# A four-block transformer chain on one core: cross attention in other tile shapes, norms on GpSimd, normalisations on ScalarE

**Profile.** The page is one execution under the profiler, slowest core; times in us unless marked ns, Lnnn a source line. Parts: engine busy times, 40 slices in busy tenths (PEclk is TensorE's granted clock), DMA queues, the critical chain, the costliest instruction groups (busy, mean ns, idle before and its releaser), DMA issues.

```text
span 634.9 us, 16358 instructions
## 1 busy us (share of the span) xinstructions
PE 564.1 (89%) x6371; PEld 401.6 (63%) x6376; DVE 552.7 (87%) x1278; ACT 414.7 (65%) x1061; POOL 238.7 (38%) x154
## 2 busy tenths in 40 slices
PE   5979789999999997999998999798989998997745
PEld 3666455588667765757756767674576786675633
DVE  3999999998888879889799978999978769999887
ACT  1435426785797696596686697697769964924724
POOL 1010342441524165173372347407326625514221
PEclk9999979999999999999999999998999999997876
DMA  9700010000300110020020020003001020000000
GB/s 311 313 2 9 2 34 18 10 4 1 84 2 2 34 28 1 1 59 3 5 54 2 3 59 3 2 2 105 2 3 34 13 57 2 2 18 1 2 18 17
DMA packets 12813, 20.92 MB, mean 33 GB/s; under 512 B 1473, under 2 KB 7873, under 8 KB 12609
## 3 DMA queue, kind: packets, MB, share of 16 engines
q1 hardware_dynamic: 12304, 19.63, 10.4%
q10 hardware_dynamic: 432, 0.25, 0.2%
HBM read 11.49 MB, written 1.05 MB: 20 GB/s over the span
## 4 chain that ended last, share of the span: by engine, by line
PE 54%; DVE 32%; issue 6%; ACT 6%; POOL 1%; DMA 1%; another core or an unknown queue 0%; DVEq 0%; SPq 0%; ACTq 0%
PE ps L715 8%; PE ps L777 6%; PE ps L698 5%; PE ps L871 4%; PE ps L846 3%; PE ps L664 3%; PE ps L805 3%; PE ps L817 3%; PE ps L790 3%; DVE rot_a L1309 3%; PE ps L835 3%; ACT probs_l L990 2%; PE ps L824 2%; DVE newton L1300 2%; DVE rot_a L1296 2%
## 5 line engine op out<-in xcount | busy, mean ns | idle before, releaser
L990 ACT ACTIVATE probs_l<-ps,neg_max_l 128x128 f32<-128x128 f32 x256 | 90.9, 383 | 12.1 <-DVE neg_max_l L1317 10.7
L602 POOL TENSOR_TENSOR probs_l<-probs_l,row_sum_l 128x1024 f32<-128x1024 f32 x32 | 61.6, 1925 | 96.7 <-DVE row_sum_l L1325 96.7
L595 POOL TENSOR_TENSOR rot_a<-rot_a,rot_b 128x1024 f32<-128x1024 f32 x32 | 75.9, 2372 | 43.0 <-DVE rot_b L1297 42.5
L938 ACT ACTIVATE probsT<-ps 128x512 f32<-128x512 f32 (+1 forms) x96 | 47.6, 530 | 32.7 <-PE ps L698 32.3
L777 PE MATMUL ps<-w_qkv,hT_l 128*128 128x512 f32 x128 | 66.5, 613 | 2.1 <-DVE hT_l L1281 1.4
L927 ACT ACTIVATE probs<-probs 128x1232 f32<-128x1232 f32 x32 | 39.7, 1242 | 35.4 <-DVE probs L1163 19.1
L973 ACT ACTIVATE squares<-ps 128x512 f32<-128x512 f32 x64 | 38.5, 609 | 31.0 <-PE ps L777 16.5
L990 ACT ACTIVATION_READ_ACCUMULATOR probs_l<-ps,neg_max_l 128x1 f32 x256 | 57.0, 223 | 0.0
L698 PE MATMUL ps<-ident,probs 128*128 128x128 f32 x320 | 50.5, 287 | 5.7 <-ACT probs L927 5.5
L573 POOL TENSOR_TENSOR probs<-probs,neg_max 128x1232 f32<-128x1232 f32 x16 | 36.9, 2306 | 47.8 <-DVE neg_max L1173 47.8
L1296 DVE TENSOR_TENSOR rot_a<-ps,rot 128x512 f32<-128x512 f32 x64 | 43.7, 683 | 10.7 <-ACT squares L973 10.2
(11 more groups left out here) (156 smaller groups left out, 1376.0 us busy)
## 6 DMA issues: line engine op xcount, KB each, us to landing
v_win<-v_win SPq DMA_DIRECT2D x56, 128.0 KB, 2.4
bias_t<-score_bias SPq DMA_DIRECT2D x1, 2464.0 KB, 18.1
layer_w<-layer SPq DMA_DIRECT2D x2, 900.0 KB, 10.6
w_qkv<-wqkv SPq DMA_DIRECT2D x2, 768.0 KB, 9.3
x_res<-x SPq DMA_DIRECT2D x4, 256.0 KB, 6.3
v_flat<-value_tables SPq DMA_DIRECT2D x4, 208.0 KB, 3.0
probs_l<-rot SPq DMA_DIRECT2D x1, 768.0 KB, 6.5
out<-x_res SPq DMA_DIRECT2D x3, 256.0 KB, 2.3
```

The costliest lines, as they stand in the source:

```text
L595: g.tensor_tensor(rot_a[:, t], rot_a[:, t], rot_b[:, t % 2], ALU.add).then_inc(rot_added.sem, 1)
L602: g.tensor_tensor(w, w, row_sum_l[:, t].unsqueeze(2).to_broadcast([P, LH, P]), ALU.mult).then_inc(probs_ready.sem, 1)
L938: a(probsT[:, first * P:end * P], ps.bank(it, "PT", t, n)[:, 0:(end - first) * P], ACT.Copy).then_inc(ps.empty(it, "PT", t, n), 1)
L990: last = a(probs_l[:, t % 2, tile(hd)], ps.bank(it, "S", t, half)[:, tile(c)], ACT.Exp, bias=neg_max_l[:, t, hd:hd + 1], accum_out=row_sum ...
```

**Starting point.**

| what | value |
|---|---|
| median of 3 runs | 644.09 us (643.1 to 644.41) |
| span of the profiled execution | 634.9 us |
| TensorE busy | 564.1 us (89%) |
| VectorE (DVE) busy | 552.7 us (87%) |
| ScalarE (ACT) busy | 414.7 us (65%) |
| GpSimd (POOL) busy | 238.7 us (38%) |
| chain of waits that ended last | TensorE 54%, VectorE 32%, issue 6%, ScalarE 6%, GpSimd 1% |

**Reference program.**

```python
# x: (4, 512, 128), ctx: (4, 77, 128), all float32; LN is a layer norm without weights
x = x + cross0(LN(x), ctx)         # 16 heads of 8, 77 keys: softmax((q Wq+bq)(k Wk+bk)^T / sqrt(8)) (v Wv+bv) Wo + bo
x = x + local(LN(x))               # two layers, each:
    # q, k, v = shift(x) @ wqkv; q, k divided by their norm (8 heads of 64), scaled, rotary
    # attention in windows of 64 with the window before; x = x + o @ wo
    # h = LN(shift(x)) * g + b; a, g = split(h @ w1 + b1); x = x + (a * gelu(g)) @ w2 + b2
x = x + cross1(LN(x), ctx, bias)   # softmax((q k^T + bias) / sqrt(8)) v @ w_out, no projections of q, k, v
x = x + bitlinear(gelu(bitlinear(LN(x), w1, b1)), w2, b2)   # integer activations, ternary weights
```

**Modification.** The four score groups of a tile become one unit of TensorE, on four banks. The values of the first cross attention go into one bank, only the columns of the heads that a chunk of keys holds. The cross output takes blocks of two heads by a chunk of keys, 17 of them; each block has a column of ones beside the eight value columns of a head, so one pass gives outputs and sums. Its result lies with two heads to 32 partitions: ScalarE copies it out, TensorE transposes it for two tiles at a time, VectorE takes the reciprocals and multiplies, TensorE transposes back and ScalarE copies. The inverse norms of q and k are formed by a power on GpSimd, tile by tile, after a guard against zero on VectorE, and GpSimd multiplies them in. ScalarE applies the layer norms of the cross attentions, of the input of the local layers and of the feed-forward, by scale and offset; the offset is formed on GpSimd. The order strings of all engines and the bank turns are new; the fillers remain 130.

```diff
+HP = 2
+OG = H // HP
+CHUNK_GROUPS = [(c * P // (HP * SK), (min((c + 1) * P, H * SK) - 1) // (HP * SK) + 1) for c in range(FK)]
+PAIRS = [(g, c) for c, (first, end) in enumerate(CHUNK_GROUPS) for g in range(first, end)]
+CHUNK_PAIRS = [(PAIRS.index((first, c)), PAIRS.index((end - 1, c)) + 1) for c, (first, end) in enumerate(CHUNK_GROUPS)]
+GROUP_CHUNKS = [[c for n, c in PAIRS if n == g] for g in range(OG)]
+STRIP_STEPS = [[(g, c) for g in range(s, OG, 4) for c in GROUP_CHUNKS[g]] for s in range(4)]
+OUTPUT_STEPS = [steps[n] for n in range(max(len(steps) for steps in STRIP_STEPS)) for steps in STRIP_STEPS if n < len(steps)]
+OW = HD + 1
+TURNS = ((0, 1), (2, 3))
...
     for t in range(TILES):
-        for half in range(2):
-            yield [(("S", t, grp), 1) for grp in (2 * half, 2 * half + 1)]
+        yield [(("S", t, grp), 1) for grp in range(GROUPS)]
...
+        yield [(("VF",), 1)]
     for t in range(TILES):
         yield from ([(("PT", t, n), 1)] for n in range(len(CHUNKS)))
+        if t == TILES // 2:
+            yield [(("OX", 0), 1)]
+        yield [(("O", t), 1)]
         if t == TILES // 2 and len(parts(it)) > 1:
-            yield [(("Y", 0), 1)]
-        yield [(("O", t), 1)]
+            yield [(("OT", 0), 1)]
+    if len(parts(it)) > 1:
+        yield [(("Y", 0), 1)]
+    yield [(("OX", 1), 1)]
+    yield [(("OT", len(parts(it)) - 1), 1)]
     yield [(("Y", len(parts(it)) - 1), 1)]
...
-        inv_sum = sb("inv_sum", [P, P])
+        o_raw = sb("o_raw", [P, 2, 2, P])
+        inv_sum = sb("inv_sum", [P, 2, H])
+        o_out = oT.rearrange("p (t d) -> p t d", t=TILES)
...
+            def inverse_root(name, it, normalised):
+                pool.wait_ge(*spread_ready[name](it, 0))
+                if it.index:
+                    pool.wait_ge(*normalised(before(it)))
+                step(g.tensor_tensor(root[name][:, 0], spread[name][:, 0], minus_half[:, 0:TILES], ALU.pow))
+                g.tensor_tensor(offset[name], neg_mean[name], root[name][:, 0], ALU.mult).then_inc(root_ready[name].sem, 1)
...
                 for t in tiles:
+                    pool.wait_ge(*norms_guarded(it, t))
+                    g.tensor_tensor(inv_norm[:, t], guarded[:, t], minus_half, ALU.pow).then_inc(norms_inverted.sem, 1)
+                    yield
                     for k in halves:
                         pool.wait_ge(*ps.drained(it, "QK", t, k))
                     g.tensor_tensor(rot_a[:, t], rot_a[:, t], rot_b[:, t % 2], ALU.add).then_inc(rot_added.sem, 1)
+                    yield
+                    pool.wait_ge(*norms_inverted(it, t))
+                    pool.wait_ge(*rot_added(it, t))
+                    qk = rot_a[:, t].rearrange("p (h d) -> p h d", d=LD)
+                    g.tensor_tensor(qk, qk, inv_norm[:, t].unsqueeze(2).to_broadcast([P, 2 * LH, LD]), ALU.mult).then_inc(qk_ready.sem, 1)
...
-                    for half in halves:
-                        for grp in (2 * half, 2 * half + 1):
-                            rows = slice(32 * grp, 32 * grp + 32)
-                            to = opens(it, "S", t, grp)
-                            mm(to[:, 0:GK].rearrange("p (h k) -> p h k", h=GH), hT[rows, tile(t)], k_diag[rows, n], start=True, stop=True,
-                               tile_position=(32 * grp, 0)).then_inc(ps.fill(it, "S", t, grp), 1)
-                        yield
+                    for grp in range(GROUPS):
+                        rows = slice(32 * grp, 32 * grp + 32)
+                        to = opens(it, "S", t, grp)
+                        mm(to[:, 0:GK].rearrange("p (h k) -> p h k", h=GH), hT[rows, tile(t)], k_diag[rows, n], start=True, stop=True,
+                           tile_position=(32 * grp, 0)).then_inc(ps.fill(it, "S", t, grp), 1)
+                    yield
 
             def value_units(it):
                 st, s = it.stage, it.index % 2
                 if st == "A":
                     pe.wait_ge(*keys_loaded[s](it))
                     pe.wait_ge(v_in, 16)
-                    for n, (a, b) in enumerate(CHUNKS):
-                        to = opens(it, "VF", n)
-                        for c in range(a, b):
-                            start = c * P % SK
-                            last = mm(to[:, tile(c - a)], keys_in[:, s, start:start + P], wv, start=True, stop=True)
-                        last.then_inc(ps.fill(it, "VF", n), 1)
-                        yield
+                    to = opens(it, "VF")
+                    for c, (first, end) in enumerate(CHUNK_GROUPS):
+                        start, pairs = c * P % SK, CHUNK_PAIRS[c]
+                        last = mm(to[:, pairs[0] * HP * HD:pairs[1] * HP * HD], keys_in[:, s, start:start + P],
+                                  wv[:, first * HP * HD:end * HP * HD], start=True, stop=True)
+                    last.then_inc(ps.fill(it, "VF"), 1)
+                    yield
+
+                def turn_back(pair):
+                    for t in TURNS[pair]:
+                        pe.wait_ge(*ps.drained(it, "O", t))
+                    to = opens(it, "OX", pair)
+                    for n, t in enumerate(TURNS[pair]):
+                        for region in range(2):
+                            last = tr(to[:, tile(2 * n + region)], o_raw[:, n, region], ident)
+                    last.then_inc(ps.fill(it, "OX", pair), 1)
+
+                def turn(part):
+                    some = parts(it)[part]
+                    for pair in range(2):
+                        if TURNS[pair][0] in some:
+                            pe.wait_ge(*ps.drained(it, "OX", pair))
+                    to = opens(it, "OT", part)
+                    for t in some:
+                        last = tr(to[:, tile(t - some[0])], o_out[:, t], ident)
+                    last.then_inc(ps.fill(it, "OT", part), 1)
...
+                    if t == TILES // 2:
+                        turn_back(0)
                         yield
                     for n in range(len(CHUNKS)):
                         pe.wait_ge(*ps.drained(it, "PT", t, n))
                     if t == 0 and st == "A":
-                        for n in range(len(CHUNKS)):
-                            pe.wait_ge(*ps.drained(it, "VF", n))
+                        pe.wait_ge(*ps.drained(it, "VF"))
                     elif t == 0:
                         pe.wait_ge(*value_tables_loaded[s](it))
                     to = opens(it, "O", t)
-                    for part in range(2):
-                        of = flat_ones if part else v_flat[:, s]
-                        for i, grp, c, first, final in OUTPUT_STEPS:
-                            last = mm(to[32 * grp:32 * grp + 32, tile(part)], of[:, i], probsT[:, tile(c)],
-                                      start=first, stop=final, tile_position=(0, 32 * grp), skip_group_check=True)
+                    for grp, c in OUTPUT_STEPS:
+                        strip, region = 32 * (grp % 4), grp // 4
+                        last = mm(to[strip:strip + 32, tile(region)], v_flat[:, s, PAIRS.index((grp, c))], probsT[:, tile(c)],
+                                  start=(c == GROUP_CHUNKS[grp][0]), stop=(c == GROUP_CHUNKS[grp][-1]), tile_position=(0, strip), skip_group_check=True)
                     last.then_inc(ps.fill(it, "O", t), 1)
                     yield
+                    if t == TILES // 2 and len(parts(it)) > 1:
+                        turn(0)
+                        yield
+                if len(parts(it)) > 1:
+                    finish(0)
+                    yield
+                turn_back(1)
+                yield
+                turn(len(parts(it)) - 1)
+                yield
...
+            def normalise(name, rooted, dst, src):
+                act.wait_ge(*rooted)
+                for t in tiles:
+                    last = a(dst[:, t], src[:, t], ACT.Identity, scale=root[name][:, 0, t:t + 1], bias=offset[name][:, t:t + 1])
+                return last
...
+                def turned(part):
+                    some = parts(it)[part]
+                    cols = slice(some[0] * P, (some[-1] + 1) * P)
+                    if it.index:
+                        act.wait_ge(*ps.full(before(it), "Y", len(parts(before(it))) - 1))
+                    act.wait_ge(*ps.full(it, "OT", part))
+                    a(oT[:, cols], ps.bank(it, "OT", part)[:, 0:len(some) * P], ACT.Copy).then_inc(ps.empty(it, "OT", part), 1)
+
                 for t in tiles:
                     if t:
                         act.wait_ge(*ps.full(it, "O", t - 1))
@@ -938,9 +1017,24 @@
                         a(probsT[:, first * P:end * P], ps.bank(it, "PT", t, n)[:, 0:(end - first) * P],
                           ACT.Copy).then_inc(ps.empty(it, "PT", t, n), 1)
                         yield
+                    if t == 2:
+                        act.wait_ge(*ps.full(it, "OX", 0))
+                    elif it.index and t == 0:
+                        act.wait_ge(*ps.full(before(it), "OX", 1))
```

(188 more changed lines are left out.)

46 lines of the change are left out of this document (23 added, 23 removed), and 72 rows, old and new, of the table ORDER.

**After the run.** The edit saved 5.8% of the run time.

The kernel after takes 605.35 us (median; 602.97 to 606.81) against 643.6 us of the kernel before, a ratio of 0.9425 with a 95% interval of 0.9379 to 0.9471: 38 us less. On a second chip it was 605.88 against 639.6 us, 0.9452 (0.9400 to 0.9504). Ratios leave out executions that ran over 1.5% slower than the fastest of their kernel; medians have all of them.

A forecast was written before the change was run, and what follows sets the result against it. The prediction took TensorE to bound the kernel, VectorE close behind. From 644 us, 35 less on TensorE, about 5 less of waits, 3 more for the tail and about 2 for new waits gave 609; it predicted 608, range 590 to 630.

The forecast's parts named there:

- TensorE's lighter work: TensorE: shorter score strips, cross output and values' matmuls, less the added transposes, were to save 35 us net.
- VectorE's relief: VectorE was to lose 120 us and no longer limit, which was to save about 5 us of waits.
- Four score strips on four banks take the time of two, 21 us less: TensorE's score matmuls: four strips in one two-strip time of 0.79 us, 0.65 us less on each of 32 tiles.
- The cross output falls by 0.67 us a tile, 21 us: TensorE's cross output: 17 blocks instead of 26 matmuls, 0.67 us less than 1.94 us a tile, 21 us.
- Transposes of 15 us are added: TensorE: 12 added transposes for each of eight items at 0.158 us each, 15 us more.
- The values' matmuls shrink by 8 us of 11.8: TensorE's values for the cross attention: narrower values were to save about 8 us of 11.8.
- The fillers: TensorE: some 30 us of its busy time was taken to be fillers.
- TensorE's saving comes off the end one for one: Whole kernel: the sum took TensorE's full net saving of 35 us off the kernel's time.
- The tail grows by 3 us: End of the kernel: a longer chain behind each output (copy, transpose, divide, transpose, copy), some 3 us more.
- GpSimd comes near 390 us and doesn't limit: GpSimd: with added products and powers (2.7 us for sixteen, 86 us in all), near 390 us, below the other engines.
- The feared chain of sum, power and product: GpSimd ahead of the scores: about 7 us a tile, TensorE waiting 48 us more, 657 us; slower given 0.10.

**Why the prediction was right in its sum, and which of its steps failed.**

The forecast was 608 us from 644 (its sum gives 609), with TensorE's lighter work as the source of most of it (35 us) and VectorE's relief as a side effect (5 us). The time came out at 605.35 us. That the sum held was luck: TensorE's part was put at over three times what it was worth, VectorE's relief at a third, the new order of the units at nothing, and these errors made up for each other.

**The main cause.** Counted from the kernel before, three parts of similar size make the gain of 35 to 38 us, and none of them is most of it. Each ratio below is to the kernel before, run on the same chip.

- TensorE's lighter work is worth about 10 us. With four score strips forced back to two at a time, the new kernel took 615.5 us, a ratio of 0.9605 where the unchanged one has 0.9452. That put back 21 us of work (score matmuls 50.4 us instead of 29.0), nearly all of the 25 us that the new tiling saves net. In the old order 30 us less TensorE work gave 11 us.
- VectorE's relief is worth about 15 us in the old order: with 87 us of its work left out and nothing else changed, the kernel before fell to 0.9757 of its time (0.9681 to 0.9832, so 11 to 20 us).
- About 10 us are left to the new order with the moves to ScalarE and GpSimd: the old order with VectorE relieved stands at 0.9757, and the new kernel with its score strips slowed at 0.9605 (0.9550 to 0.9660), the intervals just apart, though TensorE's tiling saves only some 3 us of work there. With TensorE's work cut by 30 us as well, the old order stands at 0.9591 (0.9548 to 0.9634) and the new kernel, which saves 25 us of it, at 0.9452 (0.9400 to 0.9504). Part of this is still relief, since the change takes 111 us from VectorE and the cut took 87: at 15.5 us for 87 the other 24 would be some 4 us, an estimate. What the order gives apart from the moves was not separated. The profiles show two things that go with it: the same TensorE work takes less time (the transposes of the weights 44.6 us, at a granted clock of 0.972, against 52.7 at 0.962 in the relieved old order), and ScalarE has 26 loads of an activation table instead of 32.

The new order with its moves and VectorE's relief belong together. With nearly as much work put back on VectorE as the change took from it (540.9 us busy, 552.7 before the change), the new kernel took 674.6 us, 69 us more than unchanged and 35 us more than the kernel before. So the shares depend on where one starts. The work was not put back where the old kernel had it, and some of it stood right ahead of waits (13 of the 69 us are idle time that TensorE gained ahead of one kind of transposes); whether the new order would be slower than the old one with the old load in its old places was not tested.

**Point by point.**

- *Four score strips on four banks take the time of two, 21 us less.* Right in the pace: 0.80 us for four, 0.79 us forecast. The sum was mis-sized: the score matmuls' busy time fell by 15.8 us (44.8 to 29.0), as the old kernel in places played its two units back to back and then had four strips in 0.80 us as well. The Trainium skill, TensorE: Matmul & The Clock Gate, Part 3 (packing small matmuls), says that tiles at different rows of the array overlap and that the time is then about that of one matmul; by that rule, the trace agrees, with 0.80 us for four strips of 308 columns as for two.
- *The cross output falls by 0.67 us a tile, 21 us.* Right: 1.94 to 1.25 us, and 24 us over the whole kernel (65.7 to 41.7).
- *Transposes of 15 us are added.* Right: 10.3 + 5.2 = 15.5 us.
- *The values' matmuls shrink by 8 us of 11.8.* Wrong: they took 11.3 us. There are still 80 records, each with a load of 128x128 weights of its own (192 ns in the median), and the twenty of a later item take 2.30 us, where before they took 1.95 + 0.71 us. Columns weren't what they cost; and the first item's twenty, now in one run at the start of the span, took 4.42 us, 0.22 us each. So TensorE's net was 15.8 + 24.0 - 15.5 + 0.4 less rather than 35: about 25 us, and its busy time fell by 28.7 with what fillers and other rows gave. (The fillers, named as some 30 us of TensorE's time, are more: each of their two lines alone was busy for 38 us before. No term hung on it.)
- *TensorE's saving comes off the end one for one.* This is the step that failed. With 30 us of TensorE's work left out in the old order, 11 us came off the end. In the profiled execution its busy time fell by only 13 us, since the rest of its work took longer (granted clock 0.948 instead of 0.962), and its idle time grew by 8 us.
- *VectorE's relief closes about 5 us of idle time.* Mis-sized by a factor of three: VectorE lost 111 us, 120 forecast; 87 us of relief alone gave 15.5 us, and TensorE's idle time fell by 11 us (70.8 to 59.8). In the middle of the span of the kernel after it fell by 11 us too, from 32.4 to 21.4.
- *The tail grows by 3 us.* The chain itself did: from the end of the last cross output to the end of the last output projection it is 4.6 us, against 2.1 before. What follows became shorter, so that from the last cross output to the end of the span it is 29.4 us against 30.0; from the last matmul of the local layers on it is 77.9 us against 76.1. TensorE's longest wait lies in that last part, the first row below (who waited for whom: us, times, longest); the rows of ScalarE's timeline behind it show why.

```profile
PE ps L751 <- ACT probs L998: 8.6, 1, 8.6
```

```profile
556.03 1.28 ACT L1045 ACT_TABLE_LOAD   x1
557.33 0.63 ACT L1045 ACTIVATE hidden<-hidden 128x512 f32<-128x512 f32 x1
...
562.55 1.28 ACT L998 ACT_TABLE_LOAD   x1
563.84 2.35 ACT L998 ACTIVATE probs<-probs 128x1232 f32<-128x1232 f32 x2
```

ScalarE does four tiles of the feed-forward's GELU and squares between two table loads of 1.28 us, and only then the exponential that TensorE waits for. That the change to this stage costs time at the end was not tested. The Trainium skill, ScalarE: Activation LUTs, section on what a table load costs, gives 1283 ns for the load and about 1380 ns more for a drain; the trace has the 1.28 us, and the next ACTIVATE starts 0.02 us behind it, so the second part doesn't show here.

- *GpSimd comes near 390 us and doesn't limit.* Right in its size: 390.7 us. The power for 16 elements took 2.92 us, 2.7 estimated. The feared chain of sum, power and product, 7 us a tile ahead of the scores, didn't hold up TensorE: its longest waits name ScalarE, VectorE and one DMA, and GpSimd ends 1.3 us of them. It is not free, though: GpSimd has 9% of the chain of waits that ended last, where it had 1%.

**What to carry to other kernels.**

Where every engine plays a fixed order and two of them are near 90% busy, a cut on one of them was worth a fraction of its size here (a third on TensorE, under a fifth on VectorE), and cuts on both added up. A new order made for lighter engines gave more, but it leans on the lightening: with nearly the old load on VectorE, put back in other places, the new kernel was slower than the old one. To find out which part pays, put each burden back into the new kernel and take each out of the old one; the two don't give the same price.

**What the runs showed of the hardware that was not expected.**

Float32 matmuls with a load of 128x128 weights for each hardly got cheaper with fewer columns: twenty records with 16 and 32 columns took 2.30 us, twenty with 128 columns 2.66 us (sixteen in 1.95 and four in 0.71). GpSimd's power costs by the element of a row: 736 ns for 2, 1014 for 4 and 2916 for 16, while its product of 1024 elements takes 1907 ns. With 30 us of TensorE's work left out in the old order its mean granted clock was 0.943 to 0.949, where the kernel before had 0.960 to 0.965, and the transposes of the weights, 320 as before, took 52.8 us instead of 50.5. Less work alone doesn't do that: the kernel after, with TensorE busy for 29 us less, had 0.963 to 0.968. What a lower mean clock costs in time isn't shown either: the old order with both engines lightened took 613.3 us at 0.941 and 612.3 to 613.1 at 0.958 to 0.961.
